# Three stages of a four-batch block: one stage after another, or one interleaved instruction stream per engine

## The diff under test

For the first three stages, the preparation of rows for the router (`r`) and the split of the shared weights (`s`), each engine's work is written as one generator per stage. A table gives for each engine the order in which the generators take turns: `a2 c1` is two steps of stage A, then one of stage C. The order is the same in every run; each engine still executes its own program in order. The stages get memory and PSUM banks of their own (A banks 0 and 1, B banks 2 to 5, C banks 6 and 7), so that they can be at work on different batches at once; the buffers for `fside` and `ctx` become single.

Beside the order, some work is done otherwise. The column maxima of stage A are taken by DVE from transposed blocks that PE puts into PSUM, in place of a strided reduction in SBUF and a transposition of its result. The centring of rows moves from DVE to ACT. In stage B the split into pairs is done after the transposition. The normed rows for the router go to memory and come back transposed by DMA, in place of transpositions on PE. The router's matmuls run after the second of eleven steps of the shared expert, and the routing's steps a little later than before. From the shared expert on, the rest is as it was.

```diff
+TURNS = {
+    "PE": (
+        "a12 t1 a13 c2 a2 c2 a1 c2 a5 c1 a2 c1 a2 c2 a2 b2 a2 b4 a2 b1 a1 b2 a2 b1 a1 b2 a2 b4 a5 b1 a6 b1 a2 b1 a2 "
...
+        "c1 b2 c1 b2 c3 b2 c1 b4 c1 b1 c1 b4 c1 b1 c1 b2 c1 b3 c2 b3 c1 b1 c12"
+    ),
...
+}
+
+def take_turns(turns, streams):
+    for turn in turns.split():
+        for _ in range(int(turn[1:])):
+            next(streams[turn[0]])
...
         @block.tensor
...
+            def column(b, n, src, j):
+                for t in range(TPB):
+                    last = pe.transpose(bank[n % 2][:, t * P:(t + 1) * P], src[:, t, j * P:(j + 1) * P], ident)
+                last.then_inc(a_T, 1)
...
+            take_turns(TURNS["PE"], {"a": stage_a(), "b": stage_b(), "c": stage_c(), "t": ternary()})
...
                 for c in range(FSC):
+                    if first and c == 2:
+                        pe.wait_ge(rw_lo, 1)
+                        for n in range(BATCH):
+                            pe.wait_ge(rowsT_in[n], 16)
+                            for T in range(TPB * n, TPB * n + TPB):
+                                router(T)
...
+            pe.wait_ge(sw_lo, NP)
+            pe.wait_ge(c_done, NT)
+            pe.wait_ge(rowsT_in[0], 16)
             shared_pe(0, True)
...
         @block.vector
...
-            def column_maxima(src, w, C):
-                dve.tensor_reduce(fold[:, w, 0, 0:C], src.rearrange("p t c -> p c t"), AX.X, ALU.max,
-                                  apply_absolute_value=True).then_inc(q_fold, 1)
+            def column_max(b, n, dst):
+                dve.wait_ge(a_T, 12 * b + n + 1)
+                dve.tensor_reduce(dst, bank[n % 2], AX.X, ALU.max, apply_absolute_value=True).then_inc(a_max, 1)
...
+            take_turns(TURNS["DVE"], {"a": stage_a(), "b": stage_b(), "c": stage_c(), "r": rows_r(), "s": weights_s(),
+                                      "t": ternary()})
...
         @block.scalar
...
+            def stage_a():
+                for b in range(BATCH):
+                    act.wait_ge(a_nb, b + 1)
+                    for t in range(TPB):
+                        act.activation(xnA[:, t, :], xtile(TPB * b + t), ACT.Identity, bias=nb["a"][:, t:t + 1],
+                                       scale=rstd["a"][:, t:t + 1]).then_inc(a_xn, 1)
+                        yield
...
         @block.sync
...
+            def load_rowsT(b):
+                sp.dma_start_transpose(XRT[:, b, :, :, :].rearrange("p a j t -> p (a j) t"),
+                                       normed_rows[b * SEQ:(b + 1) * SEQ, :]).then_inc(rowsT_in[b], 16)
```

More of the change, by code:

```diff
@@ L37 @@
 FSC = FS // P
[L40 to L43, removed]
+TURNS = {
[6 rows of a table added]
+    ),
+    "ACT": (
[5 rows of a table added]
+    ),
+    "DVE": (
[6 rows of a table added]
+    ),
+    "POOL": (
+        "a3 b1 a3 b1 a1 c1 a2 r2 a1 b1 a1 c1 a1 r2 b1 c1 r2 c1 r2"
+    ),
+    "SP": (
+        "c1 a1 c1 a4 c1 a1 r1 s3 c1 s7 r1 s6 r1 s12 r2"
+    ),
+}
[3 more added lines that the diff above has]
+            next(streams[turn[0]])
+HALF = FS // 2
+GATE_PIECES = [(w, j * FS + h * HALF, HALF) for w in range(2) for j in range(DC) for h in range(2)]
+SHARED_PIECES = GATE_PIECES + [(2, c * D, D) for c in range(FSC)]
+NP = len(SHARED_PIECES)
 FCH = [(0, 128), (128, 128), (256, 96)]
@@ L113, in flamingo_block @@
         tanh_ready = sem("tanh_ready")
[L114 to L121, removed]
+        halves_ready = sem("halves_ready")
+        a_fside_in = sem("a_fside_in")
+        a_ctx_in = sem("a_ctx_in")
+        a_var = sem("a_var")
+        a_root = sem("a_root")
+        a_nb = sem("a_nb")
+        a_xn = sem("a_xn")
+        a_T = sem("a_T")
+        a_max = sem("a_max")
         q_ratio = sem("q_ratio")
@@ L187, in flamingo_block @@
         d_lo = sem("d_lo")
+        rows_out = sem("rows_out")
+        rowsT_in = [sem(f"rowsT_in{b}") for b in range(BATCH)]
+        rows_back = sem("rows_back")
+        shared_in = [sem(f"shared_in{s}") for s in range(3)]
+        zeroed = sem("zeroed")
+        rows_cleared = sem("rows_cleared")
         sw_hi = sem("sw_hi")
@@ L260, in flamingo_block @@
         outscale = scal(1)
-        bs = scal(8 * TPB)
+        top1 = scal(TPB)
+        lim1 = scal(TPB)
+        inv1 = scal(TPB)
+        mul1 = scal(TPB)
+        scale1 = scal(TPB)
+        square1 = scal(TPB)
+        floor2 = scal(TPB)
+        out2 = scal(TPB)
+        top2 = scal(2 * TPB)
+        lim2 = scal(TPB)
+        inv2 = scal(TPB)
+        mul2 = scal(TPB)
+        scale2 = scal(TPB)
         negmax = scal(TPB)
@@ L374, in _, with load_fside, load_ctx @@
             sp.dma_start(bias_qk[:, 1:2], bk.rearrange("(p a) -> p a", a=1)).then_inc(const_in, 16)
[L375 to L380, removed]
+            def load_fside(b):
+                sp.dma_start(fs_buf, fside[b].rearrange("(t p) c -> p t c", p=P)).then_inc(a_fside_in, 16)
+            def load_ctx(b):
+                sp.dma_start(cx_buf, ctx[b].rearrange("(t p) c -> p t c", p=P)).then_inc(a_ctx_in, 16)
+            load_fside(0)
+            load_ctx(0)
             sp.dma_start(wupR.rearrange("p (j o) -> p j o", j=DC),
@@ new lines, in weights_s @@
+            def weights_s():
+                sp.wait_ge(rows_cleared, 16 * BATCH)
+                sp.wait_ge(a_used, BATCH)
+                for n, (src, c0, cn) in enumerate(SHARED_PIECES):
+                    wait(sp, sw_lo, n - 2)
+                    if src == 2:
+                        rows = sw_down[c0 // D * P:(c0 // D + 1) * P, :]
+                    else:
+                        rows = (sw_gate, sw_up)[src][c0 // FS * P:(c0 // FS + 1) * P, c0 % FS:c0 % FS + cn]
+                    sp.dma_start(stage[n % 3][:, 0:cn], rows).then_inc(shared_in[n % 3], 16)
+                    yield
+                    if n == len(GATE_PIECES) - 1:
+                        sp.wait_ge(b_done, NT)
+                        sp.wait_ge(rows_out, 16 * EARLY)
+                        for b in range(EARLY):
+                            load_rowsT(b)
+                        yield
@@ new lines, in weights_s @@
+            def weights_s():
+                act.wait_ge(router_in, 32)
+                act.activation(wrt16[:, 0, :, :], wrt, ACT.Copy, scale=WS).then_inc(rw_hi, 1)
+                yield
+                for n, (src, c0, cn) in enumerate(SHARED_PIECES):
+                    if n == len(GATE_PIECES):
+                        act.wait_ge(b_done, NT)
+                    act.wait_ge(shared_in[n % 3], 16 * (n // 3 + 1))
+                    act.activation(sw16[src][:, 0, c0:c0 + cn], stage[n % 3][:, 0:cn], ACT.Copy, scale=WS).then_inc(sw_hi, 1)
+                    yield
@@ L750, in shared_act @@
                     act.activation(h[:, 0, c, :], silu[:, c % 2, :], ACT.Copy).then_inc(s_hi, 1)
-                    if first and c == 0:
+                    if first and c == 1:
+                        gate_logits()
+                    if first and c == 2:
                         act.wait_ge(r_shift, 1)
@@ new lines, in stage_a @@
+            def stage_a():
+                for b in range(BATCH):
+                    pe.wait_ge(a_fside_in, 16 * (b + 1))
+                    wait(pe, a_out, TPB * b)
+                    for n in range(DC):
+                        if n >= 2:
+                            pe.wait_ge(a_max, 12 * b + n - 1)
+                        column(b, n, fs_buf, n)
+                        yield
+                    pe.wait_ge(a_xn, TPB * (b + 1))
+                    for n in range(DC, 2 * DC):
+                        pe.wait_ge(a_max, 12 * b + n - 1)
+                        column(b, n, xnA, n - DC)
+                        yield
+                    pe.wait_ge(a_ctx_in, 16 * (b + 1))
+                    for n in range(2 * DC, 2 * DC + CC):
+                        pe.wait_ge(a_max, 12 * b + n - 1)
+                        column(b, n, cx_buf, n - 2 * DC)
+                        yield
+                    pe.wait_ge(q_s, 2 * b + 1)
+                    spread(bank[0], rs_col, DC).then_inc(q_bc, 1)
+                    yield
+                    spread(bank[1], s_col, DC).then_inc(q_bc, 1)
+                    yield
+                    for t in range(2 * TPB):
+                        pe.wait_ge(q_magic, 16 * b + t + 1)
@@ L823, in stage_a_pe @@
                         if t >= 2:
-                            wait(pe, q_lhs, 8 * q + t - 1)
-                        for j in range(nk):
-                            last = pe.transpose(bank[4 + t % 2][:, j * P:(j + 1) * P], scaled[:, t, j * P:(j + 1) * P],
-                                                ident)
+                            pe.wait_ge(q_lhs, 12 * b + t - 1)
+                        rows = xnA[:, t, :] if t < TPB else fs_buf[:, t - TPB, :]
+                        for j in range(DC):
+                            last = pe.transpose(bank[t % 2][:, j * P:(j + 1) * P], rows[:, j * P:(j + 1) * P], ident)
@@ L838, in _ @@
-            for b in range(0, BATCH - 1):
-                stage_a_pe(b)
```

(134 more changed lines are left out.)

1423 lines of the change are left out of this document (765 added, 658 removed), and 14 rows, old and new, of the table TURNS.

## The program it belongs to

```python
x = x + tanh(g_xattn[0]) * vmap(expert)(layernorm(x), fside, ctx)        # stage A, per batch
#   linear(x, w): s = sqrt(colmax|x| / colmax|w|); x/s and w*s quantised to integers by row; product
#   expert: h = linear(x, fside); gate, up = split(h); linear(silu(gate) * up, ctx)
x = x + tanh(g_ffn[0]) * hbit(relu(hbit(layernorm(x), w_up)) ** 2, w_down) # stage B, per batch
#   hbit(x, w): Hadamard transform of each row, quantised by row; times ternary weights
x = x + tanh(g_xattn[1]) * (layernorm(x) @ softmax(q(ctx) @ k(ctx).T).T) # stage C, per batch
x = x + tanh(g_ffn[1]) * moe(layernorm(x), ...)                          # router, 32 experts, top 4, shared expert
```

## Baseline

| | before |
|---|---|
| median of 3 runs, us | 1452.68 (1452.47 to 1453.99) |
| profiled execution, us | 1453.64 |
| its span, us | 1451.8 |
| mean granted TensorE clock | 0.907 |
| PE busy, us | 1166.2 (80%) |
| DVE busy, us | 888.3 (61%) |
| ACT busy, us | 552.3 (38%) |
| POOL busy, us | 161.1 (11%) |
| PE's share of the chain that ended last | 59% |
| DVE's share of that chain | 20% |

### Profiler output for the unedited kernel

The page is one execution under the profiler, slowest core; times in us unless marked ns, Lnnn a source line. Parts: engine busy times, 40 slices in busy tenths (PEclk is TensorE's granted clock), DMA queues, the critical chain, the costliest instruction groups (busy, mean ns, idle before and its releaser), DMA issues.

```text
span 1451.8 us, 16784 instructions
## 1 busy us (share of the span) xinstructions
PE 1166.2 (80%) x6544; PEld 688.1 (47%) x6564; DVE 888.3 (61%) x1579; ACT 552.3 (38%) x830; POOL 161.1 (11%) x163
## 2 busy tenths in 40 slices
PE   1554454587877787885989999989999999999867
PEld 1342342243434333452434444457777777776323
DVE  5888887667485456885532212156777777774565
ACT  0552363544545334444201202145555555552110
POOL 0000000000000000000057400000000000000665
PEclk9867657888989899996999999999999999999989
DMA  9111910100000011124135600069999999993766
GB/s 329 53 44 30 405 71 1 62 1 1 0 1 1 0 44 57 58 76 178 80 127 207 218 1 1 0 191 289 299 311 312 300 292 285 277 274 114 234 208 188
DMA packets 159215, 204.05 MB, mean 141 GB/s; under 512 B 73889, under 2 KB 109345, under 8 KB 158497
## 3 DMA queue, kind: packets, MB, share of 16 engines
q1 hardware_dynamic: 148896, 169.42, 38.3%
q0 software_dynamic: 10240, 33.56, 6.9%
HBM read 123.00 MB, written 63.18 MB: 128 GB/s over the span
## 4 chain that ended last, share of the span: by engine, by line
PE 59%; DVE 20%; ACT 6%; DMA 5%; DVEq 4%; issue 3%; POOL 2%; SPq 0%; POOLq 0%
PE banks L1062 18%; PE banks L1024 12%; PE banks L1074 8%; PE banks L1043 6%; DMA rows_mem<-expert_rows,small_u 4%; DVE arena L1141 3%; PE banks L857 2%; PE banks L996 2%; PE banks L869 2%; PE banks L893 2%; DVE small L1167 2%; PE banks L915 2%; DVE small L1117 1%; PE banks L974 1%; DVE X L1580 1%
## 5 line engine op out<-in xcount | busy, mean ns | idle before, releaser
L1062 PE MATMUL banks<-rows_mem,arena 128*128 128x256 f16 (+1 forms) x2304 | 259.2, 274 | 6.6 <-DVE arena L1543 5.6
L1062 PEld LDWEIGHTS banks<-rows_mem,arena 128*128 128x128 f16 (+1 forms) x2304 | 235.5, 107 | 32.8 <-issue 7.3
L1024 PE MATMUL banks<-rowsT_mem,arena 128*128 128x512 f16 x924 | 204.0, 382 | 8.0 <-DVE arena L1351 8.0
L1024 PEld LDWEIGHTS banks<-rowsT_mem,arena 128*128 128x128 f16 x924 | 90.8, 98 | 118.6 <-DVE arena L1351 8.2
L1043 PE MATMUL banks<-arena 128*128 128x512 f16 x528 | 120.6, 392 | 18.4 <-DVE arena L1516 18.4
L551 POOL DMA_INDIRECT rows_mem<-expert_rows,small_u x64 | 70.6, 1104 | 553.3 <-DMA expert_rows<-arena 519.7
L1074 PE MATMUL banks<-arena 128*128 128x512 f16 (+1 forms) x576 | 129.7, 379 | 0.4 <-DVE arena L1563 0.4
L869 PE MATMUL banks<-rowsT_mem,arena 128*128 128x512 f16 x256 | 73.8, 441 | 29.4 <-DVE arena L1292 29.4
L747 ACT ACTIVATE arena<-banks 128x512 f32<-128x512 f32 x44 | 26.1, 593 | 187.3 <-PE banks L1024 187.3
L1043 PEld LDWEIGHTS banks<-arena 128*128 128x128 f16 x528 | 52.7, 101 | 86.3 <-DVE arena L1516 20.4
L826 PE MATMUL banks<-tab,arena 128*128 128x128 f32 x192 | 50.7, 427 | 50.1 <-ACT arena L567 40.9
(11 more groups left out here) (190 smaller groups left out, 1627.0 us busy)
## 6 DMA issues: line engine op xcount, KB each, us to landing
dispatched_rows<-arena SPq DMA_DIRECT2D x1, 16384.0 KB, 48.5
expert_rows<-arena SPq DMA_DIRECT2D x32, 512.0 KB, 5.5
rows_mem<-in_L_ffn_w_gate_dram SPq DMA_DIRECT2D x16, 704.0 KB, 6.6
rows_mem<-in_L_ffn_w_up_dram SPq DMA_DIRECT2D x16, 704.0 KB, 7.9
arena<-in_L_ffn_w_gate_dram SPq DMA_DIRECT2D x16, 704.0 KB, 6.6
arena<-in_L_ffn_w_up_dram SPq DMA_DIRECT2D x16, 704.0 KB, 7.9
shared_pairs<-arena SPq DMA_DIRECT2D x3, 2816.0 KB, 14.5
rows_mem<-in_L_ffn_w_down_dram SPq DMA_DIRECT2D x16, 512.0 KB, 4.5
```

Of the source, the lines that this page charges most:

```text
L1024: last = pe.matmul(bank[4 + 2 * (c % 2) + w][:, :], wt[:, wp, j, c * P:(c + 1) * P], XRT[:, xp, j, b * SEQ:(b + 1) * SEQ] if isinstance(b, ...
L1062: last = pe.matmul(bank[2 + c][0:fn, w * CAP:(w + 1) * CAP], wt[:, wp, j, f0:f0 + fn], erT[s][:, xp, j, :], start=(n == 0 and j == 0), sto ...
```

## On the chip

Run time went down by 10.1%.

The kernel after the change takes 1306.37 us (median of 4 runs, 1302.98 to 1309.08), the kernel before 1452.58 us beside it. The ratio is 0.8987, 95% interval 0.8974 to 0.9000. The profiled execution took 1302.98 us, with a span of 1301.2 us.

A forecast was written before the change was run, and what follows sets the result against it. The prediction took the busiest engine, DVE, as the bound: about 480 us at 87% plus 50 for first and last batches put the shared expert near 530; 530 + 10 + 776 = 1316 us, range 1280 to 1368.

The forecast's parts named there:

- The shared expert would start near 530 us: Start of the shared expert's first matmul, at 675.85 us in the kernel before: claimed near 530 us, 146 earlier.
- the forecast wait for rows that return by DMA: Inside the shared expert: this wait and the router matmuls together were claimed to cost about 10 us.
- DVE's work would fall to 420 us, PE's to 410: Work ahead of the shared expert: DVE from an estimated 475 us to about 420, PE from 435 to about 410.
- DVE's term: DVE's work before the shared expert: 475 us, less centring 28.7, residual update and router's rows some 12, cheaper column maxima.
- The busiest engine would set the pace, DVE at 87%: Overlapped stretch before the shared expert: bound by the busiest engine; DVE's work at 87% takes about 480 us.
- 50 us for the first batch and the last: Added before the shared expert: 50 us, as stage A's batch 0 and the last batch's mixing and row preparation overlap little.
- Stage A at stage B's clock: PE's work in stage A, at granted clock 0.67 before, should run at stage B's clock, 0.89 or more.
- The way to the other side: Before the shared expert: fixed-order waits end the overlap, single buffers delay stage A, router late; about 1480 us; slower: chance 0.04.
- The late router: In the way to the other side: the router, run late, stalls the shared expert by 25 us.

## Review

### Why the prediction was right

It forecast 1316 us, 1280 to 1368, and the time is 1306.4 us, 146.2 under the kernel before. The main cause is the one that it named: while one batch of one stage waits for another engine, the engines now work on other batches. This is shown: with the new steps kept and the table of turns put in series, the kernel took 1655.7 us, 349 more than with the interleaved order, although ahead of the shared expert the same 1858 matmuls ran and DVE was busy 401 us there and 391 in the change. Some 40 of the 349 us are a longer wait of TensorE for the last weights. With only stages A and B interleaved the kernel took 1503.8 us. Not shown is what the cheaper steps are worth inside the interleaved order, since the old steps were not run in it. DVE had 88.5 us less to do than before. By the share of such work that came back when DVE's work was cut in the new order (2.5 of 21.7 us, 3.6 of 12.7) that is 10 to 25 us of the 146, an estimate; if the length of the stretch went with DVE's work over its 83%, it would be 106 us.

**The shared expert would start near 530 us.** It starts at 516.4 us, 159.4 us earlier than before. From there to the end it is 784.8 us, of which 7.7 are the router's matmuls and a gap among them; forecast were 786, of which 10. The gap, 2.75 us, is put down to no wait, so it is not shown to be the forecast wait for rows that return by DMA.

**DVE's work would fall to 420 us, PE's to 410.** DVE's fell from 479.5 to 391.0 us, PE's from 434.4 to 397.0. DVE's term was mis-sized by 29 us, though the terms taken off it were right as far as they went (475 - 28.7 - 12 - 9 makes 425, which was rounded down). The column maxima fell by 21 us where 9 were forecast: the second reduction, 8.6 us, went away with the strided one, and the new ones cost 32.0 where 35 were put down. Two groups of copies, 2.8 and 2.7 us, also went to ACT. And the small operations that make stage B's row scales cost 20.5 us, where they had cost 30.2; the forecast had no term for them.

**The busiest engine would set the pace, DVE at 87%.** This step failed. DVE was busy 83% from 120 to 480 us, where PE had 86%. And with half the columns left out of four of stage B's DVE operations, 21.7 us of work, the shared expert started 2.5 us earlier. The same cut in four of stage A's operations, 12.7 us, gave 3.6, nearly all of it in the first batch; leaving half of the matmuls of stage B's second Hadamard transform out, 16.9 us of PE's busy time, gave 6.1. Neither DVE's nor PE's work alone sets the pace, as far as it was cut; ACT, busy 65% there, was not cut. The table of turns is fixed, so an engine that is done sooner stands at its next turn until another engine's result is there: in the run with less DVE work in stage A, DVE waited 10.0 us instead of 5.9 for ACT at one step of stage B. That the order as a whole sets the pace is argued from this, not shown: no other order of all three stages was tried. What would shorten the stretch most, another order or less work on several engines together, stays open.

**50 us for the first batch and the last,** on top of DVE's work over its utilisation. The term came out: at the 83.3% that DVE reached from 120 to 480 us its 391 us take 469 us, which leaves 47 of the 516.4. (DVE's whole idle time at the two ends is more, 46 us up to 120 us and 19 from 480 us on, 65 together; but at 83% some of it is already counted.) So two errors met, and that the sum is so close is in part luck: the smaller DVE work takes some 31 us off the start at 87%, the lower utilisation puts 20 back. A part of the last term had another cause than the one forecast: at the very end PE stood 14.5 us for the last pieces of the shared expert's weights, which SyncE issued only from 491.57 us on, behind three transposing transfers of the normed rows. Whether they could come earlier was not tried.

**Stage A at stage B's clock.** Right: 0.92 from 90 to 360 us, for the stages' work together, where stage A had 0.67 before. In stage A it is a small part of the gain, as far as tested: in the serial kernel, extra matmuls that raised that stage's clock from 0.66 to 0.80 saved 12.4 us. For stages B and C it was not tested; an estimate from above for all three is 95 of the 349 us, the fall in PE's busy time from the serial kernel to the change.

**The way to the other side**, a fixed order at which every engine stands, did not come about. The late router, put at 25 us there, cost 7.7. What the fixed order costs is not measured; the small gains of the cuts point to it.

The Trainium skill, Perfetto Trace Analysis, section Optimization Strategy, says that where the most contended engine changes from one regime of a kernel to the next, interleaving the regimes may help. The traces agree: DVE led in stage A (49.75 us of 60, PE 29.55), PE in stage B (46.29, DVE 38.26), and interleaving the stages brought 1306.4 us where the serial order took 1655.7. The same page of the Trainium skill, section Identifying the Most-Contended Engine, takes occupancy as the measure for VectorE, asks for other measures for TensorE, and advises to optimise the most contended engine first. After this change that paid little for DVE: it stands at 83%, and 21.7 and 12.7 us less of its work brought 2.5 and 3.6 us.

### What to carry to other kernels

Where stages follow each other and no engine is over about 85% busy in any of them, as here, look for independent batches before making single steps cheaper: the order was worth 349 us (some 40 of them at the last weights), and the cheaper steps in series ran 202 us slower than the old kernel, which had pulled some steps ahead. To estimate the overlapped stretch, divide the work of the busiest engines by a utilisation that is below full, and add something for the first batch and the last; here DVE's 391 us over 0.833, and 47 us, make the 516 us. Once the order is fixed, do not expect a cut in one engine's work to come back in full; measure it, or make the order again.

### What the runs showed of the hardware that was not expected

TensorE's busy time for the same 1858 matmuls was 492.3 us in series, at a mean granted clock of 0.75, and 397.0 us in the change, at 0.89: TensorE's busy time is read together with its granted clock, and busy times of two orders are not amounts of work. A busy time that is left out does not show in full either: with 128 of the 256 matmuls of stage B's second transform left out, the granted clock from 120 to 480 us was 0.91 where the change had 0.94, and the 128 that stayed took 35.0 us where 256 had taken 61.2. (With PE's work untouched and less for DVE in stage B the clock was 0.92, so not all of that fall goes with PE's work.) And the lower clock cost little in stage A in series: at a clock of 0.66 its batches were 68 us apart, at 0.80, with extra matmuls that nothing reads, 67.

The batches of stage A came 90.5 us apart with stage B beside them and 94.0 us with B and C, though stage C's groups of PE add up to 111.0 us busy in the change, 28 us a batch. Stage B's last update came 17.2 us later with C beside it (474.7 in place of 457.5 us), and from there to the shared expert it was 41.7 us in place of 254.5. So the third stage went mostly into waits that were still there.
